# Attention: values of two key tiles issued together, four buffers of exponentials

### What does this kernel compute?

```python
xw = jnp.einsum('bhtd,hde->bhte', x_h, w_att_val)
att = jnp.einsum('bhte,bhse->bhts', xw, x_h) / jnp.sqrt(d)
att = jax.nn.softmax(att, axis=-1)
vx = x @ wv_w.T + wv_b        # then split into heads
out = att @ vx                 # then the output projection
```

### Which lines change?

The values of an even key tile are no longer issued in its own turn; at every odd tile the values of both are issued, one group behind the other, at the place where the odd tile's stood. Pt has four buffers in place of two, and ACT waits for the values of four tiles back in place of two.

```diff
-        Pt = [sb(f"Pt{i}", [P, L]) for i in range(2)]
+        Pt = [sb(f"Pt{i}", [P, L]) for i in range(4)]
...
-                    if not isinstance(n, int) or n * KT + kt >= 2:
-
-                        act.wait_ge(av_done, n * KT + (kt - 1))
+                    if not isinstance(n, int) or n * KT + kt >= 4:
+
+                        act.wait_ge(av_done, n * KT + (kt - 3))
...
-                        a.activation(Pt[kt % 2][:, half * 2 * QC:(half + 1) * 2 * QC], psS[half][:].rearrange("p a c -> p (a c)"),
+                        a.activation(Pt[kt % 4][:, half * 2 * QC:(half + 1) * 2 * QC], psS[half][:].rearrange("p a c -> p (a c)"),
...
-                    last = t_.matmul(psO[32 * j:32 * j + 32], Vh[r % 2][:, kt], Pt[kt % 2][:, j * QC:(j + 1) * QC],
+                    last = t_.matmul(psO[32 * j:32 * j + 32], Vh[r % 2][:, kt], Pt[kt % 4][:, j * QC:(j + 1) * QC],
...
                     if is_there(n + ahead):
                         for_max(n + ahead, r + ahead, t, 2)
-                    if not is_there(nn):
-                        pe.wait_ge(exp_done, k + 2)
-                    times_values(n, r, kt)
+                    if kt % 2 == 1:
+                        if not is_there(nn):
+                            pe.wait_ge(exp_done, k + 2)
+                        times_values(n, r, kt - 1)
+                        times_values(n, r, kt)
                     if is_there(n + ahead):
                         for_max(n + ahead, r + ahead, t, 3)
```

### What did one profiled run look like?

The page is one execution under the profiler, slowest core; times in us unless marked ns, Lnnn a source line. Parts: engine busy times, 40 slices in busy tenths (PEclk is TensorE's granted clock), DMA queues, the critical chain, the costliest instruction groups (busy, mean ns, idle before and its releaser), DMA issues. The chain is left out here.

```text
span 2680.8 us, 50904 instructions
## 1 busy us (share of the span) xinstructions
PE 2415.7 (90%) x17672; PEld 1120.8 (42%) x17672; DVE 1985.5 (74%) x3851; ACT 1445.2 (54%) x1859; POOL 361.0 (13%) x716
## 2 busy tenths in 40 slices
PE   4616688899999889999999999999999999997988
PEld 4515566566666423333323323323323323332777
DVE  8494244566556589998989989989989989981555
ACT  4413244423333226666666666666666666666443
POOL 2413255412122360000000000000000000000000
PEclk9758799899999969999999999999999999999999
DMA  4536666101211230101010010101001010100000
GB/s 135 122 60 136 192 170 166 39 1 52 67 40 52 91 100 17 33 17 33 17 33 17 21 29 17 33 17 33 17 17 33 17 33 17 33 5 1 16 24 24
DMA packets 125279, 132.43 MB, mean 49 GB/s; under 512 B 28272, under 2 KB 100336, under 8 KB 124912
## 3 DMA queue, kind: packets, MB, share of 16 engines
q1 hardware_dynamic: 122736, 124.97, 17.0%
q0 software_dynamic: 2304, 4.21, 1.0%
HBM read 74.17 MB, written 46.14 MB: 45 GB/s over the span
## 5 line engine op out<-in xcount | busy, mean ns | idle before, releaser
L1625 ACT ACTIVATE e_Pt<-e_psS 128x1024 f32<-128x1024 f32 x1024 | 993.0, 1021 | 492.7 <-PE e_psS L1659 489.5
L1521 DVE TENSOR_REDUCE e_mx<-e_psM 128x1 f32<-128x512 f32 x1024 | 658.8, 686 | 59.1 <-PE e_psM L1650 55.8
L1521 DVE TENSOR_REDUCE mx<-e_psM 128x1 f32<-128x512 f32 x984 | 633.1, 686 | 78.7 <-PE e_psM L1650 75.4
L1670 PE MATMUL e_psO<-e_Pt,e_Vh 128*32 128x512 f32 x4096 | 548.8, 608 | 0.7 <-ACT e_Pt L1625 0.7
L1650 PE MATMUL e_psM<-e_XS,e_QS 96*128 96x512 bf16 x1536 | 533.1, 387 | 5.8 <-DVE e_mx L1521 5.1
L1659 PE MATMUL e_psS<-e_QS,e_XS 128*128 128x512 bf16 x1536 | 458.9, 381 | 17.1 <-issue 15.0
L1650 PEld LDWEIGHTS e_psM<-e_XS,e_QS 96*128 96x128 bf16 x1536 | 148.6, 97 | 478.6 <-DVE e_mx L1521 227.0
L1659 PEld LDWEIGHTS e_psS<-e_QS,e_XS 128*128 128x128 bf16 x1536 | 147.8, 98 | 170.5 <-ACT e_Pt L1625 23.8
L1599 POOL TENSOR_TENSOR e_M<-e_mneg,e_one 128x16 bf16<-128x16 f32 x32 | 7.1, 221 | 1367.6 <-DVE e_mneg L1526 1367.5
L1272 ACT ACTIVATE m_sg<-m_psG 128x512 f32<-128x512 f32 x64 | 38.2, 597 | 254.9 <-PE m_psG L1332 254.9
L1670 PEld LDWEIGHTS e_psO<-e_Pt,e_Vh 128*32 128x32 f32 x4096 | 81.1, 108 | 215.9 <-issue 214.3
(11 more groups left out here) (252 smaller groups left out, 2549.3 us busy)
## 6 DMA issues: line engine op xcount, KB each, us to landing
e_QS<-qp SPq DMA_DIRECT2D x144, 64.0 KB, 2.5
e_XS<-xp SPq DMA_DIRECT2D x144, 64.0 KB, 2.5
kv<-a_vs SPq DMA_DIRECT2D x8, 1024.0 KB, 8.8
d_kn<-kv SPq DMA_DIRECT2D x32, 256.0 KB, 3.1
d_kg<-kv SPq DMA_DIRECT2D x64, 128.0 KB, 3.0
d_tbd<-tn SPq DMA_DIRECT2D x128, 64.0 KB, 2.0
vx<-m_vst SPq DMA_DIRECT2D x8, 1024.0 KB, 6.3
e_Vh<-vx SPq DMA_DIRECT2D x32, 256.0 KB, 2.6
```

The lines of the kernel that those rows point to most:

```text
L1521: v.reduce_max(mx[r % 2][:, t, q:q + 1], psM[place(t * NQC + q) % MB][:], AX.X).then_inc(max_used, 1)
L1625: a.activation(Pt[kt % 2][:, half * 2 * QC:(half + 1) * 2 * QC], psS[half][:].rearrange("p a c -> p (a c)"), ACT.Exp, scale=float(d) ** -0 ...
L1670: last = t_.matmul(psO[32 * j:32 * j + 32], Vh[r % 2][:, kt], Pt[kt % 2][:, j * QC:(j + 1) * QC], start=(kt == 0), stop=(kt == KT - 1))
```

### How fast was the old version?

| | us |
|---|---|
| Time, median of 3 runs | 2682.32 (2681.38 to 2683.3) |
| The profiled execution: time, and its span | 2682.88, 2680.8 |
| PE matmul busy | 2415.7 (90%) |
| DVE busy | 1985.5 (74%) |
| ACT busy | 1445.2 (54%) |
| POOL busy | 361.0 (13%) |
| mean granted PE clock | 0.949 |

### Faster or slower?

Change in run time: +2.3%.

| | before | after |
|---|---|---|
| Time, us, median (lowest to highest) | 2681.85 (2681.36 to 2683.3) | 2742.84 (2739.89 to 2743.36) |
| Ratio to before, 95% interval | | 1.0229 (1.0205 to 1.0252) |
| Span of the profiled execution, us | 2680.8 | 2741.4 |
| mean granted PE clock | 0.949 | 0.951 |
| DVE's normalisations, from the first to the last head, us | 1034.4 to 2458.7 | 1031.4 to 2515.1 |

The kernel is 61 us slower. The granted clock is the same in both profiles (0.949 and 0.951), so it did not do it. From the first to the last head's normalisation is 1424.3 us before and 1483.7 us after: 59 of the 61 us lie there.

The account below looks back on a forecast made before the run. It took PE as full and DVE nearly so, with the joined values making a loop through DVE and three psM banks the limit. +78 us for 245 pairs and 5 us for normalisations gave 2682 + 83 = 2765 us, range 2722 to 2798.

Parts of the forecast that it names:

- 0.25 us of slack a tile: While maxima are computed: PE is busy throughout, DVE for 2.59 of 2.84 us a tile, leaving DVE 0.25 us.
- the loop: From one odd tile's fourth quarter to the next, through DVE's reductions and psM banks: 5.99 us against 5.67, +0.32 us.
- the forecast of +78 us: The +0.32 us a pair, over the 245 pairs of tiles beside which maxima are computed: +78 us.
- The saving on PE: Joining two groups of values can save PE one switch of kind per pair, estimated 0.1 to 0.2 of 5.67 us.
- The counter-case: psM ring does not bind, PE saves 0.21 us in each of 245 pairs: 2630 us; held unlikely, faster given 0.12.
- ACT has room: ScalarE is busy 1.94 of 2.84 us a tile, and four buffers keep it from waiting for the values.
- The last tiles: Maxima run beside 490 of 512 tiles; no cost was counted for the remaining tiles.
- Each head: Each head's normalisation, last step 0.42 us on DVE, falls into the loop's DVE leg; 5 us allowed in all.

### Why the prediction held, and which terms were off

**The main cause.** Two groups of matmuls with the values in a row keep TensorE (PE) for 1.86 us from computing scores, and the three psM banks cannot carry VectorE (DVE) over that. Before the groups PE waits until DVE has reduced the fourth 512 scores of the even tile, whose bank it needs; then it does both groups, while DVE empties what it has and stands for 0.87 us. A pair of tiles takes 5.85 us against 5.67 before. Shown: with each reduction halved the changed kernel took 2685.6 us instead of 2742.8, level with the kernel before (ratio 0.9999, 0.9983 to 1.0015); with each exponential halved instead it took 2737.9 us, and the pair stayed at 5.85 us.

**What bounds the kernel.** The prediction said that PE was full and DVE nearly so, with 0.25 us of slack a tile. Right: with the reductions and exponentials of the kernel before halved, its tile stayed at 2.84 us.

**The direction and the loop.** The prediction said that the last score matmul before the values would wait for DVE to reduce the even tile's fourth scores, and added up the loop from one pair's last score matmul to the next: 0.43 us until DVE starts, five reductions, the release of PE, the way to the values, and both groups, 5.99 us. The mechanism was right; the loop measured 5.85 us, +0.18 us a pair and not +0.32. The step that was off is the reductions: they were priced at 0.648 us each from runs of four, and took 4.98/8 = 0.62 us in a run of eight, 3.11 and not 3.24 us for five. The two groups of values took 1.86 us from their start to the next matmul, where 1.92 was used. The two misses together are 0.19 us; the release of PE and the way to the values, 0.13 and 0.32 us, were 0.05 us longer than taken. Over 245 pairs the forecast of +78 us should have been +44.

**The saving on PE.** The prediction estimated that joining the groups could save PE 0.1 to 0.2 us a pair, and said that it would not be collected. It is 0.24 us: with both DVE and ScalarE (ACT) halved the changed kernel's pair is 5.43 us, against 5.67 us of the kernel before with the same halving. The Trainium skill, "TensorEngine Tiling (Array Packing)", Key Properties, says that changing the tiling mode drains TensorE. The traces agree in so far as halving the number of changes between full-width scores and the 32-column values saved these 0.24 us; that it is a drain they do not show, and the two kinds differ in type too (bf16 and f32).

**The counter-case.** The prediction's strongest case against itself was 2630 us: the psM banks do not bind, and PE saves 0.21 us in each of 245 pairs. With the reductions halved the banks did not bind, and the time was still 2685.6 us, because the next limit was ACT: its two psS halves are not refilled during the values either, and a pair takes 5.68 us. With the exponentials halved as well it was 2619.3 us. So the counter-case lacked a second barrier; the prediction had said that ACT has room (1.94 of 2.84 us a tile), which is true of the average and not of the order.

**The last tiles.** The prediction counted nothing for the 22 tiles beside which no maxima are computed. There ACT was the limit before: two tiles took 4.23 us, with ACT busy for 3.88, and 3.93 us (twice 1.97) with the work of ACT and DVE halved. Joined groups starve ACT for 1.32 us a pair: 5.09 us, 11 x 0.86 = 9 us in all. With the values of these tiles alone put back in each tile's own turn the kernel took 2733.4 us; the times alone do not settle it, as the intervals overlap, but in the trace of the stretch two tiles are back at 4.23 us.

**Each head.** The prediction allowed 5 us in all for the normalisation in DVE's part of the loop. The profile has more. From one head's normalisation to the next is 45.82 us before and 47.80 after, in 22 of the 31 steps. Of these 1.98 us the loop is 8 x 0.18 = 1.44. The pair with the normalisation takes 6.69 us (values from 1511.59 to 1518.28) against 6.11 before (2382.56 to 2388.67), 0.40 us beyond the common 0.18; in two of the last heads it takes 6.49 us. One more pair takes 6.00 us and not 5.85: there DVE also takes the maximum over the whole head, 0.22 us, which the prediction did not count:

```profile
1100.60 1.92 PE L1670 MATMUL e_psO<-e_Pt,e_Vh 128*32 128x512 f32 x16
...
1103.61 0.22 DVE L1526 TENSOR_REDUCE e_mneg<-e_mx 128x16 f32<-128x64 f32 x1
...
1106.60 1.92 PE L1670 MATMUL e_psO<-e_Pt,e_Vh 128*32 128x512 f32 x16
```

That is 0.55 us a head beyond the loop, some 16 us in all. About 7 us come back elsewhere. Every fourth head, where a new pass of the program's loop over four heads begins, PE stands for over 2 us without a wait that the profile shows (2.44 us up to 1213.80 before, 2.31 us up to 1218.46 after). These six heads take 49.85 us on average before and 50.64 after, so they lost 0.8 us each and not 1.98. Why they lost less was not tested.

**The sum.** 83 us were forecast and 61 measured: the loop was priced 34 us too high; 9 us of the last tiles and about 11 us at the heads were missing, and about 7 us did not come due in every fourth head. These terms give 62 us. The range, 2722 to 2798 us, held the 2742.8 us, and the total came nearer than the loop alone, since errors of opposite signs partly cancelled: that part was luck.

**The buffers.** Four Pt buffers, with the values of each tile in its own turn, gave 2683.5 us, ratio 1.0000 (0.9988 to 1.0013): neither their place nor ACT's freedom to run ahead matters.

### What carries over to other kernels?

Work that feeds other engines should be spread in PE's order: a long block that feeds nobody, with the delays before and behind it, drains what its consumers hold in their PSUM buffers. Here DVE held 1.87 us of work in three banks and got nothing new for 2.74 us, of which the values were 1.86. Such a gap costs time when, with the consumer's own work, it fills more than PE needs: 4.98 + 0.87 = 5.85 us a pair for DVE, against 5.43 for PE. Joining like matmuls does save PE time, 0.24 us a pair here, but count every consumer's loop from issue to release and not its average load, and do it again for stretches in which another engine is the limit. Where the first barrier is lifted, look for the second before promising the gain.

### What was not expected of the hardware?

DVE's reductions of 128x512 out of PSUM took 0.62 us each in a run of eight and 0.65 us in a run of four (4.98/8 and 2.59/4), since the last of a run shows the 0.69 us that a single one takes; a loop that passes through a run should be priced from the spacing. Two groups of values behind each other cost less than twice one: one group occupies PE for 0.99 us up to the next matmul of another kind, two for 1.86 us.
